# A rebuilt token stage: fewer exponentials and GpSimd operations, half-tile convolution, new engine order

**Profile.** The page is one execution under the profiler, slowest core; times in us unless marked ns, Lnnn a source line. Parts: engine busy times, 40 slices in busy tenths (PEclk is TensorE's granted clock), DMA queues, the critical chain, the costliest instruction groups (busy, mean ns, idle before and its releaser), DMA issues.

```text
span 1127.5 us, 19138 instructions
## 1 busy us (share of the span) xinstructions
PE 968.4 (86%) x5678; PEld 835.3 (74%) x5678; DVE 857.8 (76%) x2096; ACT 601.4 (53%) x1102; POOL 669.2 (59%) x592
## 2 busy tenths in 40 slices
PE   5887887799876414999999999999998999999994
PEld 5565765577554313998998998998998998899894
DVE  2889899989999744778678777777777777778762
ACT  1766676677566203455555555555555455456441
POOL 1358787877788445457457457457557457547524
PEclk9999899879886656999999999999998999999998
DMA  8324433443311135455555556456466456456413
GB/s 247 112 85 114 125 86 98 120 118 84 98 42 29 43 29 201 169 121 142 176 130 141 165 142 141 144 160 140 135 170 137 124 148 169 132 139 178 135 24 38
DMA packets 72696, 138.98 MB, mean 123 GB/s; under 512 B 11949, under 2 KB 63790, under 8 KB 68682
## 3 DMA queue, kind: packets, MB, share of 16 engines
q0 software_dynamic: 31136, 98.34, 33.4%
q1 hardware_dynamic: 41514, 40.08, 12.8%
HBM read 110.52 MB, written 27.86 MB: 123 GB/s over the span
## 4 chain that ended last, share of the span: by engine, by line
PE 53%; DMA 2%; DVE 2%; POOL 2%; issue 1%; ACT 1%; another core or an unknown queue 0%; POOLq 0%; ACTq 0%; DVEq 0%
PE hp L1146 26%; PE acc L1158 25%; PE xt L1133 2%; DMA tid<-expert_lists,idx 1%; POOL out_rows L1073 1%; DVE wlo L1185 1%; DMA xg<-token_rows,tid 1%; POOL xg L1028 0%; DVE xlo L1189 0%; ACT hid L1111 0%; DVE hhi L1242 0%; DMA out_rows<-yout,dest 0%; DVE hlo L1244 0%; POOL raw L1018 0%
## 5 line engine op out<-in xcount | busy, mean ns | idle before, releaser
L1111 ACT ACTIVATE hid<-hp,b 128x512 f32<-128x512 f32 (+1 forms) x248 | 158.3, 638 | 312.9 <-PE hp L1146 269.4
L1158 PE MATMUL acc<-whi,hhi 128*128 128x256 f32 x880 | 248.0, 282 | 0.0
L1158 PE MATMUL acc<-whi,hlo 128*128 128x256 f32 x880 | 247.6, 281 | 0.0
L1158 PE MATMUL acc<-wlo,hhi 128*128 128x256 f32 x880 | 247.0, 281 | 0.0
L1242 DVE CAST hhi<-hid 128x512 fp32r<-128x512 f32 (+1 forms) x248 | 106.3, 429 | 162.9 <-ACT hid L1111 146.4
L1073 POOL DMA_INDIRECT out_rows<-yout,dest x110 | 179.5, 1631 | 66.3 <-issue 45.4
L1146 PE MATMUL hp<-xhi,whi 128*128 128x512 f32 (+1 forms) x496 | 189.9, 383 | 16.6 <-DVE xlo L1189 11.2
L1146 PE MATMUL hp<-xlo,whi 128*128 128x512 f32 (+1 forms) x496 | 186.4, 376 | 0.0
L1146 PE MATMUL hp<-xhi,wlo 128*128 128x512 f32 (+1 forms) x496 | 186.3, 376 | 0.0
L1158 PEld LDWEIGHTS acc<-wlo,hhi 128*128 128x128 f32 x880 | 166.9, 190 | 9.2
L1158 PEld LDWEIGHTS acc<-whi,hhi 128*128 128x128 f32 x880 | 166.8, 189 | 9.0
(11 more groups left out here) (198 smaller groups left out, 1659.7 us busy)
## 6 DMA issues: line engine op xcount, KB each, us to landing
xin<-in_x SPq DMA_DIRECT2D x32, 512.0 KB
xin<-in_x SPq DMA_DIRECT2D x32, 256.0 KB
token_rows<-xs SPq DMA_DIRECT2D x16, 259.0 KB
out_rows<-h SPq DMA_DIRECT2D x16, 256.0 KB, 3.4
token_rows<-xs SPq DMA_DIRECT2D x32, 64.8 KB
out_rows<-h SPq DMA_DIRECT2D x32, 64.0 KB, 3.2
xg<-token_rows,tid POOLq DMA_INDIRECT x110
out_rows<-yout,dest POOLq DMA_INDIRECT x110
```

Of the source, the lines that this page charges most:

```text
L1111: act.activation(hid[:, c % 2, 0:j.r * P], hp[c % 2][:, 0:j.r * P], ACT.Relu, bias=b1[:, j.s, c:c + 1]).then_inc(hid_done, 1)
L1158: last = pe.matmul(acc_of(j, r), h_[:, c % 4, r * P:(r + 1) * P], w_[:, j.s, at:at + C], start=c == 0 and n == 0 and r % 2 == 0, stop=c == ...
```

**Old kernel.**

| | us |
|---|---|
| median of 3 runs | 1128.09 (1127.57 to 1131.99) |
| profiled execution | 1129.62, span 1127.5 |
| VectorE busy in the span | 857.8 (76%) |
| TensorE matmul busy | 968.4 (86%) |
| ScalarE busy | 601.4 (53%) |
| GpSimd busy | 669.2 (59%) |

**Reference program.**

```python
h = tok(x, h0)                                # two stride-2 convolutions along time: (32, 750, 256) -> (32, 192, 256)
h = h + attn(layernorm(h), Wk, Wr, Wo, time_decay, time_first)
h = h + ffn(layernorm(h), router_w, router_b, W1, b1, W2, b2)   # top-2 of 8 experts, 256 -> 1024 -> 256
...
# attn: k = x Wk, v = r = x Wr, w = -exp(time_decay), u = time_first; per channel, over time:
ww = u + kt
q = jnp.maximum(pp, ww)
e1 = jnp.exp(pp - q)
e2 = jnp.exp(ww - q)
y = (e1 * a + e2 * vt) / (e1 * b + e2)
ww2 = pp + w
q2 = jnp.maximum(ww2, kt)
e1b = jnp.exp(ww2 - q2)
e2b = jnp.exp(kt - q2)
carry = (e1b * a + e2b * vt, e1b * b + e2b, q2)
...
out = sigmoid(r) * y;  return out Wo
```

**Modification.** Only the token stage changes. VectorE's `dl` no longer holds u, so that one ScalarE exponential `ey = exp(dl + u)`, clamped at 2^55, weighs the newest token in numerator and denominator; the two outputs' other weights (e1y, e2y) and the products t1 and t3 go away. The clamping of the scans' exponents moves from VectorE (`dn_s`) to ScalarE (`dist`), and one exponential of double width makes both scan inputs. Denominator and sigmoid divisor lie side by side in `div`, inverted by one double-width Ln and Exp, and multiplied in one after the other. The inverse roots of both norms move from GpSimd to ScalarE (Ln, Exp), the bias of the norm to VectorE (`shift`). The normalised tile `xn` is written at the start of the next round. GpSimd keeps the list scatter and gets two operations that fill one column of k and of v. The convolution writes half tiles of 64 output rows, with five half-width matmuls per sequence in place of four full-width ones, and runs as a whole at the start of a round. The order of operations changes on every engine.

```diff
+HALVES = [[s for s in range(K_FIRST) if P * s <= 4 * (o + REST - 1) + 3 and P * (s + 1) > 4 * o - 3 * LEFT] for o in (0, REST)]
+HALF_N = max(len(b) for b in HALVES)
...
+CAP = 2.0 ** 55
+BEFORE = -30.0
...
 
             def body(p0, p1, p2, p3, p4):
-                if p2:
-                    pool.wait_ge(exps, p2.at(4, 3))
-                    pool.wait_ge(kr_taken, p2.at(4, 4))
-                    pool.wait_ge(state, p2.at(N_STATE))
-                    pool.tensor_tensor(t2[:, :, :], e2y[:, :, :], v[:, p2.s], ALU.mult).then_inc(t2_done, 1)
-                if p3:
-                    rstd(p3, ln2, N_LN2, mv2, ve2, rs2, mr2, nb2, rstd2)
-                if p2:
-                    pool.wait_ge(exps, p2.at(4, 4))
-                    pool.wait_ge(state, p2.at(N_STATE, 2))
-                    pool.tensor_tensor(t3[:, :, :], e1y[:, :, :], sb_[:, :, 0:T], ALU.mult).then_inc(t3_done, 1)
-                if p0:
-                    pool.wait_ge(xn_ready, p0.at(3))
-                    rstd(p0, ln1, N_LN1, mv1, ve1, rs1, mr1, nb1, rstd1)
+                if p1:
+                    pool.wait_ge(kr_taken, p1.at(4, 2))
+                    pool.tensor_tensor(kpad[:, p1.s, :, 0:1], kpad[:, p1.s, :, 1:2], c_before[:, :, :], ALU.add).then_inc(seeded, 1)
+                    pool.wait_ge(kr_taken, p1.at(4, 4))
+                    pool.tensor_tensor(v[:, p1.s, :, 0:1], v[:, p1.s, :, 1:2], c_one[:, :, :], ALU.mult).then_inc(seeded, 1)
...
+                def root(q, stats, n, at, var, lv, rs, done):
...
+                    act.wait_ge(stats, q.at(n, at))
+                    act.activation(lv[:, :], var, ACT.Ln, bias=c_eps[:, 0:1]).then_inc(done, 1)
+                    act.wait_ge(done, q.at(2, 1))
+                    act.activation(rs[:, :], lv[:, :], ACT.Exp, scale=-0.5).then_inc(done, 1)
...
+                if p1:
+                    act.wait_ge(ln1, p1.at(N_LN1, N_LN1))
...
+                    for t in range(3):
+                        act.activation(xn[:, t, :], tile_of_h(p1, t), ACT.Identity,
+                                       bias=nb1[:, t:t + 1], scale=rs1[:, t:t + 1]).then_inc(xn_ready, 1)
                 if p2:
                     act.wait_ge(state, p2.at(N_STATE))
...
+                    act.wait_ge(diffs, p2.at(N_DIFF, 2))
                     for k in range(HC):
-                        act.wait_ge(diffs, p2.at(N_DIFF, 2 + k))
                         a = slice(2 * k, 2 * k + 2)
-                        act.activation(up_s[:, a, :], dl[:, a, :], ACT.Relu, bias=nuw[:, k:k + 1]).then_inc(clamped, 1)
-                    act.wait_ge(diffs, p2.at(N_DIFF, 5))
-                    act.activation(e2s[:, :, 1:TP], dn_s[:, :, :], ACT.Exp).then_inc(exps, 1)
-                    act.wait_ge(clamped, p2.at(4, 2))
-                    act.activation(e1s[:, :, 1:TP], up_s[:, :, :], ACT.Exp, scale=-1.0).then_inc(exps, 1)
+                        act.activation(ey[:, a, :], dl[:, a, :], ACT.Exp, bias=u[:, k:k + 1]).then_inc(exps, 1)
+                    for n, (sign, bias) in enumerate(((1.0, nw), (-1.0, w))):
+                        for k in range(HC):
+                            a = slice(2 * k, 2 * k + 2)
+                            act.activation(dist[:, n, a, :], dl[:, a, :], ACT.Relu, bias=bias[:, k:k + 1], scale=sign).then_inc(clamped, 1)
...
                 if p2:
...
-                    for sign, dst in ((-1.0, e2y), (1.0, e1y)):
-                        act.activation(dst[:, :, :], dl[:, :, :], ACT.Relu, scale=sign).then_inc(clamped, 1)
-                    for k, dst in enumerate((e2y, e1y)):
...
-                        act.activation(dst[:, :, :], dst[:, :, :], ACT.Exp, scale=-1.0).then_inc(exps, 1)
-                    act.wait_ge(kr_taken, p2.at(4, 4))
-                    act.activation(er[:, :], v[:, p2.s].rearrange("p a t -> p (a t)"), ACT.Exp, scale=-1.0).then_inc(er_ready, 1)
+                    act.wait_ge(clamped, p2.at(4, 4))
+                    act.activation(es[:, :, :, 1:TP], dist[:, :, :, :], ACT.Exp, scale=-1.0).then_inc(exps, 1)
+                    act.activation(er[:, :, :], v[:, p2.s, :, 1:TP], ACT.Exp, scale=-1.0).then_inc(er_ready, 1)
...
+                if p3:
+                    root(p3, ln2, N_LN2, 7, mv2[:, :, 1], lv2, rs2, rstd2)
...
-                        for t in range(3):
-                            act.activation(xn[:, t, :], tile_of_h(p0, t), ACT.Identity,
-                                           bias=nb1[:, t:t + 1], scale=rs1[:, t:t + 1]).then_inc(xn_ready, 1)
...
-                    act.wait_ge(state, p2.at(N_STATE, 8))
-                    act.activation(lnd[:, :], dsg[:, :], ACT.Ln).then_inc(inv_ready, 1)
+                    act.wait_ge(state, p2.at(N_STATE, 5))
+                    act.activation(lnd[:, :, :], div[:, :, :], ACT.Ln).then_inc(inv_ready, 1)
+                if p0:
+                    root(p0, ln1, N_LN1, 6, mv1[:, :, 1], lv1, rs1, rstd1)
+                if p2:
                     act.wait_ge(inv_ready, p2.at(2, 1))
-                    act.wait_ge(o_ready, p2.at(2))
-                    act.activation(inv[:, :], lnd[:, :], ACT.Exp, scale=-1.0).then_inc(inv_ready, 1)
+                    act.wait_ge(o_ready, p2.at(N_OUT))
+                    act.activation(inv[:, :, :], lnd[:, :, :], ACT.Exp, scale=-1.0).then_inc(inv_ready, 1)
...
                 for b in range(2):
-                    for s in range(K_FIRST):
-                        pe.matmul(conv_ps[:, b * C:(b + 1) * C], filt[:, s, :], xin[:, q.s, b, s, :],
-                                  start=s == 0, stop=s == K_FIRST - 1)
+                    for n in range(HALF_N):
+                        for half, blocks in enumerate(HALVES):
+                            if n < len(blocks):
+                                rows_ = slice(half * REST, (half + 1) * REST)
+                                pe.matmul(conv_ps[rows_, b * C:(b + 1) * C], filt[:, blocks[n], rows_], xin[:, q.s, b, blocks[n], :],
+                                          start=n == 0, stop=n == len(blocks) - 1)
...
             def conv_rest(q):
-                for b in range(2):
-                    for s in range(K_REST):
-                        last = pe.matmul(conv_ps[:, 2 * C:3 * C], filt_rest[:, s, b, :], xin[:, q.s, b, K_FIRST + s, :],
-                                         start=b == 0 and s == 0, stop=b == 1 and s == K_REST - 1)
+                for s in range(K_REST):
+                    for b in range(2):
+                        last = pe.matmul(conv_ps[b * REST:(b + 1) * REST, 2 * C:3 * C], filt_rest[:, s, :], xin[:, q.s, b, K_FIRST + s, :],
+                                         start=s == 0, stop=s == K_REST - 1)
...
                     conv_first(p0)
+                    conv_rest(p0)
...
                     for k in range(HC):
                         transposes(xn, kr_ps[k], t1_done, k, True)
                 if p3:
                     project(p3)
-                if p0:
-                    conv_rest(p0)
-                if p1:
-                    if p1.first():
-                        pe.wait_ge(loaded, 16 * 5)
-                    pe.wait_ge(t1_taken, p1.at(HC, HC))
-                    kr(p1, 0)
                 if p4:
                     ranks(p4)
                 if p1:
-                    kr(p1, 1)
-                    kr(p1, 2)
+                    pe.wait_ge(t1_taken, p1.at(HC, HC))
+                    for j in range(3):
+                        kr(p1, j)
...
-            def aggregate(q, st, mv, n, at, done):
+            def statistics(q, src, st, mv, done, n, at, step):
                 dve.wait_ge(done, q.at(n, at))
                 dve.sem_inc(stats_seen, 1)
                 for t in range(3):
+                    dve.bn_stats(st[:, t, :], src(t)).then_inc(done, 1)
+                    step()
+                for t in range(3):
+                    dve.wait_ge(done, q.at(n, at + t + 1))
+                    dve.sem_inc(stats_seen, 1)
                     dve.bn_aggr(mv[:, t, :], st[:, t, :]).then_inc(done, 1)
+
+            def shift(q, mv, rs, nb, roots, used, done):
+                dve.wait_ge(roots, q.at(2, 2))
+                dve.wait_ge(used, q.at(3))
+                dve.scalar_tensor_tensor(out=nb[:, :], in0=mv[:, :, 0], scalar=-1.0, in1=rs[:, :], op0=ALU.mult, op1=ALU.mult).then_inc(done, 1)
...
+                    dve.wait_ge(seeded, p2.at(2, 1))
...
-                        dve.scalar_tensor_tensor(out=dl[:, a, :], in0=kpad[:, p2.s, a, 1:TP], scalar=u[:, k:k + 1], in1=pp[:, a, 0:T],
-                                                 op0=ALU.add, op1=ALU.subtract).then_inc(diffs, 1)
...
-                        dve.tensor_scalar(dn_s[:, a, :], dl[:, a, :], uw[:, k:k + 1], 0.0, ALU.subtract, ALU.min).then_inc(diffs, 1)
...
+                    dve.tensor_tensor(dl[:, :, :], kpad[:, p2.s, :, 1:TP], pp[:, :, 0:T], ALU.subtract).then_inc(diffs, 1)
...
+                    dve.tensor_tensor(num[:, :], num[:, :], inv[:, 0, :], ALU.mult).then_inc(o_ready, 1)
...
```

(184 more changed lines are left out.)

68 lines of the change are left out of this document (21 added, 47 removed).

**Estimate beforehand.** VectorE's work was taken to bound the 22.5 us round; losing about 3.5 us, it would end near TensorE, giving about 19.5 us. Saving 3.0 us over about 17 rounds, 51 us, gave 1076 us, 8 times in 10 between 1050 and 1112.

**Effect.** New time over old: 1.0071, so slower.

The changed kernel takes 1138.49 us (median of 13 runs, 1135.02 to 1141.32), the kernel before, measured with it, 1130.46. The ratio is 1.0071, with a 95% interval of 1.0053 to 1.0089. The forecast was 1076.

The account below looks back on a forecast made before the run.

Parts of the forecast that it names:

- forecast saving: Token stage: 3.0 us saved a round, over about 17 rounds 51 us; the expert stage untouched.
- VectorE sets the pace before: Full rounds of the token stage: VectorE busy 24.27 of 25 us, about 21.4 of a 22.5 us round.
- VectorE loses 3.5 us a round: Token-stage rounds: shorter num and oh, no dn_s pair, one wide dl; VectorE's work falls to some 18 us.
- The reading that GpSimd held VectorE up: num and oh run long beside GpSimd's products; removing both products gives back about 1.4 and 1.2 us a round.
- ScalarE gets about 1 us more and has room: Token-stage rounds: ScalarE, busy 16.95 of 25 us before, takes about 1 us more work and has room for it.
- TensorE's half-width convolution: Ten matmuls in place of eight: cost 0.9 us if run one after the other, save as much if halves overlap.
- The step that failed: Shortening VectorE's list shortens the round until TensorE, at about 18.5 us, stands in the way; expected round about 19.5 us.
- The rival: One round's longer chain no longer fits, TensorE waits mid-order: round 23.5 us, about 1145 us; chance of slower 0.09.

**Why the prediction was wrong.**

**What set the time.** The forecast saving did not come because the round of the changed kernel is no longer set by how much VectorE has to do (18.8 us), but by a closed chain of waits through TensorE, VectorE and ScalarE, fixed by the order of operations in their lists. In three of ten full rounds the chain took 21.6 to 21.8 us. In the other seven a projection on it ran at a lower granted clock behind a wait of 3.2 us (2.2 to 2.8 us in place of 1.5), and it took 23.3 to 23.6. The mean is 22.97 us a round, against 22.46 before, so ten rounds took 5 us more, where 30 less were forecast. Moving three small groups of operations earlier in ScalarE's order (two copies, the wide Ln with the roots of the first norm, and the gate exponential), with all work kept, took the round to 20.29 us and the kernel to 0.969 of the time before; moving the gate exponential alone took it to 0.979. An extra VectorE operation of 0.94 us a round, set into one of the waits, left the time as it was (1.0047 of the kernel before, against 1.0071 without it).

**VectorE sets the pace before: right.** It was 95% busy in the full rounds, with waits of about 1 us a round.

**VectorE loses 3.5 us a round: right in kind, too large.** It lost 2.5 us, from 21.3 to 18.8. The reading that GpSimd held VectorE up was right: the addition num took 2.36 us while a GpSimd product ran, and 0.96 with the products gone; a routing step, oh, fell from 1.41 to 0.18. These are the 1.4 and 1.2 us that were forecast for them. The Trainium skill, page SBUF — State Buffer, section "SBUF: two separate sides", says that when a VectorE operation with two SBUF inputs meets a GpSimd operation that reads SBUF, the first to start has the port pair they share for its whole instruction and the other blocks; the trace agrees, with 2.36 against 0.96 us for num. Part of what is missing can be read from the timeline, and wasn't tested: the small routing steps, which depend on one another, now stand in a row and start 0.21 us apart, where one behind a large operation costs about 0.1.

**ScalarE gets about 1 us more and has room: right on the amount, wrong on what follows.** It has 16.1 us a round against 15.2, and is 70% busy. But room in the sum is not room in the order. In the round read from the timeline ScalarE stood still 4.15 us ahead of a copy that waited for TensorE, with the Ln and the root that VectorE needed behind it.

**TensorE's half-width convolution: right direction, too small.** The forecast was 0.9 us a round either way. In early rounds at the full clock, the full-width matmuls (24 records in the trace, two to a matmul) took 5.58 us (3.69 and 1.89), and the half-width ones (28 records) 3.67 (30.25 to 33.92 us), since they overlap in pairs (starts 0.06 us apart): 1.9 us less. Not all of it is kept in the full rounds: in the long round read from the timeline the half-width ones took 5.4 us, at a mean granted clock of 0.68. Putting the full-width ones back made the kernel slower still, 1.0157.

**The step that failed** is the sentence that what shortens VectorE's own list shortens the round until TensorE stands in the way, and with it the 19.5 us. It compared the engines' sums and took the larger. That bound is nearly reached (20.29 us) once the order allows it. The changed order did not: it put the first norm's root and shift, which VectorE waits for up to 2.3 us, between one round's last scan and the next round's first, and left the copy of v ahead of the Ln and of that root.

**The rival had been named:** that the chain of one round no longer fits and TensorE waits in its midst, with a round of 23.5 us and 1145 us. It happened nearly to the number (22.97 and 1138), but slower had only 9 chances in 100. Its chain had not been added up, so the nearness of the number is luck. The terms were in the trace of the kernel before: projection 2.8, sum 0.95, statistics about 1.7, xs 1.6, transposes 0.9, projection to v 1.5, copies 1.4, num, scan, dl, two products with inv 5.7, and an estimate of 1.5 for the double-width Ln: some 18 us at the full clock, before any hand-over between engines, any wait inside the stretch, or any matmul at the lower clock. A sum that close to VectorE's new list could not be called a 1-in-11 risk.

**Not all of the 8 us lie in the full rounds.** Ten of them account for 5 us. Shorter last rounds give some of it back: the last residual sum starts 3.2 us later than before (393.5 against 390.4 us). The last step of the routing comes 2.3 us later (407.6 against 405.3), the first fetch of the expert stage 4.5 us later (430.1 against 425.6), and its first matmul 4.8 us later. The other 3 us lie in the expert stage, whose code is the same (693.8 us from its first matmul on, against 690.6). Neither stretch was tested. So the chain is shown as the reason why the forecast saving of 51 us stayed out; of the 8 us by which the time rose, the token stage's rounds account for 2 to 5, and the rest stays open.

**What to carry to other kernels.**

When an engine that is 95% busy loses work in a software pipeline with fixed orders, add up the closed chain of one round, from an operation to the same operation of the next pair, through every in-order list that it crosses; the round is no shorter than the larger of the fullest engine and that chain. Where it splits into two branches, add up both, and ask where TensorE will stand still once they are shorter: with only the two copies moved both branches shrank, but the new wait lay ahead of the output projection, and its lower clock took the gain away. Look for an engine that stands still in front of an operation while the next one in its list has its inputs: moving that one up adds no work.

**What the hardware showed that was not expected.**

A wait on the chain can cost more than its length, through TensorE's clock. After a wait of 3.2 us the transposes and a projection ran at 0.54 to 0.56 of the full clock, near the lower of its two levels (1.2 of 2.4 GHz), and took 3.85 us. Its length alone doesn't decide: in the round before, behind a wait of 3.2 us too, they ran at 1.00 and took 2.1 us (199.56 to 201.70). With the wait cut to 2.3 us by the earlier gate exponential alone, two of ten full rounds were long, in place of seven. With only the two copies moved, the wait lay ahead of the output projection instead, which in the round read ran at 0.62 and took 4.4 us in place of 2.8. The Trainium skill, page TensorE: Matmul & The Clock Gate, section "What's actually happening", says that the default state is the throttled one and activity releases it; these stretches agree, in that each drop to 0.54 to 0.62 follows a wait of TensorE.
